# The expert stage opens with 13 tiles of the first five pairs

## What was changed

Thirteen tiles (FIRST) are formed from the tokens of the first five pairs alone. Their blocks are chosen, sorted and read out during the eighth pair's slots (new uses first0, first1 and first2 of the transpose banks). The four slots behind these, which held the last PV, output projections, ranks, lists and the one sort, are gone as slots: their parts are placed between the products of tiles 0 to 10 (route_products on TensorE, routing_work on VectorE). The rest of the places are ordered after that, in tiles 7 to 10, for tile 13 on. These 13 tiles are unrolled. One expert matrix fewer is split during attention (EARLY is 7) and one more in the tiles; gathered rows and their transposes get buffers of their own, and the two halves of a down product share one PSUM bank, which leaves the two transpose banks to the routing. The number of tiles stays 39. The diff, cut to its core:

```diff
 SINGLES = PLACES - 2 * WIDE
 TILES = WIDE + SINGLES
+FIRST_PAIRS = 5
+FIRST = (FIRST_PAIRS * TOK * TOPK - EXPERTS * (TOK - 1) + TOK - 1) // TOK
+REST = PLACES - 2 * FIRST
 MAT = 2048
 MATS = 2 * EXPERTS
-EARLY = PAIRS
+EARLY = PAIRS - 1
+SHARED = PAIRS
 LATE_MATS = MATS - EARLY
 W_SCALE = 32.0
...
-def ranks_at_once(i):
-    return isinstance(i, int) and PAIRS - 1 <= i <= PAIRS
+def made(i):
+    return not isinstance(i, int) or 0 <= i < EARLY
 SPLIT_USES = ("z", "p0", "p1", "xn", "x2")
-LIST_USES = ("list0", "list1", "last0", "last1")
+LIST_USES = ("list0", "list1", "last0", "last1", "last_ranks")
+TABLE_USES = ("first0", "first1", "first2", "table0", "table1", "table2")
 def bank_uses(i, group):
+    if isinstance(i, int) and i == PAIRS:
+        return (["z", "p0", "p1"], ["z"], ["ranks", "x2"],
+                ["logits", "last_ranks", "list0", "list1", "last0", "last1", "table0", "table1", "table2"])[group]
     uses = []
     if real(i, group - 2):
         uses.append("z")
@@ -91,16 +97,14 @@
         uses.append("logits")
     if group == 3 and real_pair(i, -2):
         uses += ["list0", "list1"]
-    if group == 3 and ranks_at_once(i):
-        uses.append("ranks")
-    if group == 3 and isinstance(i, int) and i == PAIRS:
-        uses += ["last0", "last1"]
     if group == 0 and real_pair(i, 1):
         uses.append("xn")
-    if group == 0 and real_pair(i, -2) and not ranks_at_once(i - 1):
+    if group == 0 and real_pair(i, -2):
         uses.append("ranks")
     if group == 2 and real_pair(i, -1):
         uses.append("x2")
+    if isinstance(i, int) and i == PAIRS - 1 and group < 3:
+        uses.append(f"first{group}")
...
+        gathered = rows_in
...
-        up_bank, down_bank, xt_bank, table_bank = bank[0:4], bank[4:6], bank[6], bank[7]
-        sort_bank, sorted_bank = bank[0], bank[1]
+        up_bank, xt_bank = bank[0:4], bank[6]
+        down_bank = [bank[7][:, sub * D:(sub + 1) * D] for sub in range(2)]
...
+            def counts_and_lists(i, g, kind, number):
+                dst = open_t(i, g, kind)
+                pe.wait_ge(split_done, 3 * number + 3)
+                pe.wait_ge(const16_ready, 9)
+                pe.matmul(dst[:, 0:1], pick_wide[:, :, :].rearrange("p e j -> p (e j)"), ones[:, 0:1],
+                          start=True, stop=False, skip_group_check=True)
+                pe.matmul(dst[:, 0:1], base_row[:, :, :].rearrange("p e j -> p (e j)"), ones[0:1, 0:1],
+                          start=False, stop=True, skip_group_check=True)
+                for k, source in enumerate((list_id, list_gate)):
+                    last = pe.transpose(dst[:, (k + 1) * P:(k + 2) * P], source[:, :], ident[:, :])
+                last.then_inc(t_full, 1)
+            def first_order(i, g):
+                dst = open_t(i, g, "first1")
+                pe.wait_ge(table_math, 1)
+                pe.matmul(dst[:, 0:1], before[:, :], full[:, :], start=True, stop=True).then_inc(t_full, 1)
+            def last_order(i, g):
+                dst = open_t(i, g, "table1")
+                pe.wait_ge(table_math, FLAGS_LEFT)
+                pe.matmul(dst[:, 0:2], before[:, :], flags[:, 0:2], start=True, stop=True)
+                pe.matmul(dst[:, 2:3], ones[:, :], flags[:, 0:1], start=True, stop=True).then_inc(t_full, 1)
+            def sort(i, g, kind, width, step):
+                dst = open_t(i, g, kind)
+                pe.wait_ge(table_math, step)
+                for k in range(2):
+                    pe.matmul(dst[:, k * width:(k + 1) * width], list_t[:, k, :], one_hot_f[:, 0:width], start=True, stop=True)
+                pe.matmul(dst[0:1, 2 * width:3 * width], half_col16[:, :], one_hot[:, 0:width],
+                          start=True, stop=True).then_inc(t_full, 1)
...
+            z_transpose(PAIRS, 0)
             gathered_transpose(0)
+            p_transpose(PAIRS, 0, 0)
+            p_transpose(PAIRS, 0, 1)
+            wo(PAIRS, 0)
+            pe.wait_ge(table_read, 1)
             expert, base = base_of(0)
-            for q in range(4):
-                up_product(0, q, expert, base)
-                if q >= 2:
-                    down_product(0, q - 2, base)
+            pe.wait_ge(k_read, 2 * STEPS)
+            pe.wait_ge(v_ready, STEPS)
+            up_product(0, 0, expert, base)
+            pv(PAIRS, 0)
+            up_product(0, 1, expert, base)
+            z_transpose(PAIRS, 1)
+            up_product(0, 2, expert, base)
+            wo(PAIRS, 1)
             gathered_transpose(1)
+            up_product(0, 3, expert, base)
+            down_product(0, 0, base)
+            down_product(0, 1, base)
+            def route_products(t, side):
+                if (t, side) == (1, 0):
+                    ranks(PAIRS, 2)
+                if (t, side) == (1, 1):
+                    dst = open_t(PAIRS, 2, "x2")
+                    pe.wait_ge(x2n_done, 2 * PAIRS)
+                    x_transpose(dst, x2n, t_full)
+                if (t, side) == (2, 1):
+                    logits(PAIRS, 3)
+                if (t, side) == (4, 0):
+                    ranks(PAIRS, 3, "last_ranks")
+                if (t, side) == (4, 1):
+                    lists(PAIRS, 3, "list0", 0)
+                    lists(PAIRS, 3, "list1", 1)
+                if (t, side) == (6, 1):
+                    lists(PAIRS, 3, "last0", 0)
+                    lists(PAIRS, 3, "last1", 1)
+                if (t, side) == (7, 1):
+                    counts_and_lists(PAIRS, 3, "table0", 1)
+                if (t, side) == (8, 1):
+                    last_order(PAIRS, 3)
+                if (t, side) == (10, 0):
+                    sort(PAIRS, 3, "table2", REST, LAST_SORT)
...
+                if isinstance(t, int):
+                    route_products(t, 0)
...
+            last_base = base
+            for t in range(1, FIRST):
+                last_base = tile(t, last_base)
+            pe.wait_ge(table_read, 2)
...
+                    if isinstance(t, int) and (t, q) == (3, 1):
+                        act.wait_ge(routing, ROUTE_STEPS * (PAIRS - 1) + (ROUTE_SHIFTED - 1))
+                        act.activation(weight[:, :, :], shifted[:, :, :], ACT.Exp, scale=1.0 / W_SCALE).then_inc(gates_exped, 1)
...
+            def first_flags(i, g):
+                src = trans_bank[t_bank(i, g, "first0")]
+                dve.wait_ge(t_full, t_use(i, g, "first0") + 1)
+                dve.tensor_tensor(full[:, :], src[:, 0:1], first_starts[:, :], ALU.is_gt).then_inc(table_math, 1)
+                dve.tensor_copy(list_t[:, :, :].rearrange("p n r -> p (n r)"), src[:, P:3 * P]).then_inc(t_lo_done, 1)
+            def first_places(i, g):
+                dve.wait_ge(t_full, t_use(i, g, "first1") + 1)
+                dve.scalar_tensor_tensor(out=first_at[:, :], in0=trans_bank[t_bank(i, g, "first1")][:, 0:1], scalar=1.0,
+                                         in1=full[:, :], op0=ALU.add, op1=ALU.mult).then_inc(t_lo_done, 1)
+                dve.wait_ge(t_lo_done, t_use(i, g, "first1") + 1)
+                table_step(2, dve.tensor_scalar(one_hot_f[:, 0:2 * FIRST], place_row[:, 0:2 * FIRST], first_at[:, :], None, ALU.is_equal))
+                dve.tensor_copy(one_hot[:, 0:2 * FIRST], one_hot_f[:, 0:2 * FIRST]).then_inc(table_math, 1)
+            def first_sorted(i, g):
+                src = trans_bank[t_bank(i, g, "first2")]
+                dve.wait_ge(t_full, t_use(i, g, "first2") + 1)
+                dve.tensor_scalar(place_id[:, 0:2 * FIRST], src[:, 0:2 * FIRST], -1.0, None, ALU.add).then_inc(sorted_ready, 1)
+                dve.tensor_copy(place_gate[:, 0:2 * FIRST], src[:, 2 * FIRST:4 * FIRST]).then_inc(sorted_ready, 1)
+                dve.tensor_copy(table[:, 0:FIRST], src[0:1, 4 * FIRST:6 * FIRST].rearrange("p (t a) -> p t a", a=2)[:, :, 0]
+                                ).then_inc(table_read, 1)
+                dve.wait_ge(sorted_ready, 2)
+                dve.wait_ge(table_read, 1)
+                dve.engine_nop().then_inc(t_lo_done, 1)
...
+            def routing_work(t, q):
+                if (t, q) == (1, 2):
+                    for number in range(9, 16):
+                        route(PAIRS, 2, number)
+                if (t, q) == (1, 3):
+                    for number in range(16, ROUTE_STEPS + 2):
+                        route(PAIRS, 2, number)
+                if (t, q) == (2, 0):
+                    t_low(PAIRS, 2, "x2", x2t_hi[:, :, :].rearrange("p c (b t) -> p c b t", b=2),
+                          x2t_lo[:, :, :].rearrange("p c (b t) -> p c b t", b=2))
+                if (t, q) == (3, 0):
+                    last_routes(range(1, 4))
+                if (t, q) == (3, 1):
+                    last_routes(range(4, 7))
+                if (t, q) == (3, 2):
+                    last_routes(range(7, 9))
+                    dve.wait_ge(t_full, t_use(PAIRS - 1, 3, "list1") + 1)
+                    find_rows(dve, PAIRS - 2, 0, 4)
+                if (t, q) == (3, 3):
```

(180 more changed lines are left out.)

285 lines of the change are left out of this document (159 added, 126 removed).

## The program it belongs to

```python
def _L0_xattn_ref(qx, kx, vx, maskPAD, ...):
    q = (qx @ WQ_w.T + WQ_b) ...; k = (kx @ WK_w.T + WK_b) ...; v = (vx @ WV_w.T + WV_b) ...
    scores = einsum('bhqd,bhkd->bhqk', q, k) / sqrt(DK)
    scores = where(maskPAD == 0, -2 ** 15 + 1, scores)
    z = einsum('bhqk,bhkd->bhqd', softmax(scores), v)
    return z @ WO_w.T + WO_b

def _L0_ffn_ref(x, router_w, up_w, down_w):
    routing_weights = softmax(einsum('bsd,de->bse', x, router_w))
    topk_weights, topk_indices = top_k(routing_weights, 4)
    topk_weights = topk_weights / sum(topk_weights)
    h = gelu(einsum('bsd,edh->bseh', x, up_w))
    expert_outputs = einsum('bseh,ehd->bsed', h, down_w)
    return sum(topk_weights * take(expert_outputs, topk_indices))

x = x + _L0_xattn_ref(_layernorm(x), ctx, ctx, mask, ...)
x = x + _L0_ffn_ref(_layernorm(x), router_w, up_w, down_w)
```

## Baseline

| | before |
|---|---|
| device time, median of 3 runs | 830.98 us (830.32 to 832.74) |
| the profiled execution's own time | 832.22 us |
| its span in the trace | 830.5 us |
| TensorE matmul busy | 723.5 us (87%) |
| VectorE busy | 478.2 us (58%) |
| ScalarE busy | 462.0 us (56%) |
| GpSimd busy | 337.1 us (41%) |
| mean granted clock of TensorE | 0.953 |

### One profiled run, no edit

How to read it: one execution, slowest core, us unless ns; L and a number is a source line. 1 busy time by engine, 2 the same in 40 slices (tenths; PEclk the granted TensorE clock), 3 DMA queues, 4 the chain that set the end, 5 groups by cost and what they waited for, 6 DMA issues and landing times.

```text
span 830.5 us, 22708 instructions
## 1 busy us (share of the span) xinstructions
PE 723.5 (87%) x7281; PEld 623.8 (75%) x7282; DVE 478.2 (58%) x1434; ACT 462.0 (56%) x1184; POOL 337.1 (41%) x361
## 2 busy tenths in 40 slices
PE   5889989897979897742599999999999999999986
PEld 4678878786868786531488888888888888888774
DVE  4757888878787888866244444444533334333332
ACT  4567778686867676711265655556544444444432
POOL 3103127273736362710335444454444455443432
PEclk9899999999999999955699999999999999999999
DMA  8302121212121110102134433443223333222321
GB/s 298 115 2 71 53 84 39 82 38 83 38 82 38 57 38 1 39 1 76 39 90 101 91 93 95 101 89 52 43 44 51 51 51 44 41 48 33 52 34 20
DMA packets 31657, 51.82 MB, mean 62 GB/s; under 512 B 4128, under 2 KB 26400, under 8 KB 29440
## 3 DMA queue, kind: packets, MB, share of 16 engines
q0 software_dynamic: 13632, 18.62, 13.5%
q1 hardware_dynamic: 16976, 25.32, 9.1%
q10 hardware_dynamic: 1008, 7.34, 2.7%
HBM read 37.77 MB, written 13.50 MB: 62 GB/s over the span
## 4 chain that ended last, share of the span: by engine, by line
PE 66%; DVE 18%; issue 8%; ACT 5%; DMA 1%; DVEq 1%; SPq 0%; POOL 0%; POOLq 0%; ACTq 0%
PE bank L485 20%; PE bank L486 19%; PE bank L487 18%; PE bank L531 3%; PE bank L525 2%; DVE rows L1075 2%; PE bank L501 2%; DVE probs L1042 2%; DVE pt L1025 2%; PE bank L517 1%; DVE bn L1063 1%; ACT pt L844 1%; DVE zt_lo L1025 1%; DVE lead L1118 1%; DVE v_lo L1052 1%
## 5 line engine op out<-in xcount | busy, mean ns | idle before, releaser
L1408 DVE TENSOR_TENSOR pt<-probs 128x512 f16<-128x512 f32 (+1 forms) x156 | 100.6, 645 | 247.7 <-ACT probs L977 247.7
L1603 POOL DMA_INDIRECT out<-y_rows,place_id x71 | 115.6, 1628 | 207.4 <-DVE y_rows L1427 183.4
L976 ACT ACTIVATE probs<-bank 128x512 f16<-128x512 f32 (+1 forms) x156 | 87.3, 560 | 189.2 <-PE bank L487 189.2
L485 PE MATMUL bank<-v_hi,e_w 128*128 128x256 f16 (+1 forms) x624 | 163.6, 266 | 10.7 <-issue 5.8
L487 PE MATMUL bank<-v_hi,e_w 128*128 128x256 f16 (+1 forms) x624 | 163.6, 265 | 0.0
L486 PE MATMUL bank<-v_lo,e_w 128*128 128x256 f16 (+1 forms) x624 | 163.1, 265 | 0.0
L485 PE MATMUL bank<-e_w,probs 128*128 x568 | 155.3, 273 | 4.3 <-DVE y_rows L1427 3.8
L486 PE MATMUL bank<-e_w,probs 128*128 x568 | 155.3, 273 | 0.0
L487 PE MATMUL bank<-e_w,pt 128*128 x568 | 154.8, 273 | 0.0
L835 ACT ACTIVATE probs<-probs,low 128x128 f32<-128x128 f32 x256 | 99.6, 394 | 7.4 <-DVE low L1042 7.2
L1592 POOL DMA_INDIRECT rows<-normed,place_id x71 | 72.8, 1026 | 53.6 <-issue 44.8
(11 more groups left out here) (213 smaller groups left out, 1732.7 us busy)
## 6 DMA issues: line engine op xcount, KB each, us to landing
stage<-in_expert_w SPq DMA_DIRECT2D x9, 1024.0 KB, 4.8
stage<-in_expert_w ACTq DMA_DIRECT2D x7, 1024.0 KB, 5.0
e_w<-in_attn_w SPq DMA_DIRECT2D x3, 768.0 KB, 8.3
x_in<-in_x SPq DMA_DIRECT2D x8, 256.0 KB, 4.5
ctxt<-in_ctx_t SPq DMA_DIRECT2D x8, 256.0 KB, 2.6
x_res<-in_x SPq DMA_DIRECT2D x8, 256.0 KB, 2.9
out<-x SPq DMA_DIRECT2D x8, 256.0 KB, 2.2
normed<-rows SPq DMA_DIRECT2D x8, 256.0 KB, 2.2
```

Source lines behind the costliest of these rows:

```text
L485: pe.matmul(dst, left_hi, right_hi, start=first, stop=False, skip_group_check=check)
L976: act.activation(act_hi[:, q, :, 0:width], flat, ACT.Gelu_apprx_tanh, scale=1.0 / W_SCALE).then_inc(gelu_hi_done, 1)
L1408: dve.tensor_tensor(act_lo[:, q, :, 0:width], act_f[:, q % 2, :, 0:width], act_hi[:, q, :, 0:width], ALU.subtract).then_inc(act_ready, 1)
L1603: pool.indirect_dma_start(out=out_flat, out_offset=bass.IndirectOffsetOnAxis(ap=place_id[:, places(t) + sub:places(t) + sub + 1], axis=0), ...
```

## On the chip

The edit saved 4.9% of the run time.

The changed kernel takes 790.58 us (median of 4 runs, 787.8 to 792.25) against 830.74 us before: a ratio of 0.9509, 95% interval 0.9477 to 0.954, or 40.2 us less. The profiled execution of the changed kernel is its fastest one (787.8 us, span 786.1 us), so the two traces differ by more, 830.5 - 786.1 = 44.4 us.

What follows compares the result with a forecast made beforehand. TensorE was taken to starve along a chain of small steps between attention and the first expert product; covering it with tiles saves 47 us and gives back 14: 831 - 47 + 14 = 798 us, range 786 to 813.

Steps and rivals of the forecast that it cites:

- 47 us of covered idle time: From attention's last scalings (349.48 us) to the first expert product (405.71 us): 56.2 us shrink at best to 9.5, saving 47 us.
- 14 us given back: Costs set against the 47 us saved: interleaving tile 0, VectorE's routing work, table loads and the first order.
- 9.5 us of TensorE's own work: From 350 to 400 us TensorE is busy 16.2 us at clocks of 0.50 to 0.67, about 9.5 us at full clock.
- 6 us for placing the last product of attention's probabilities and values (PV) and the output projections inside tile 0: Tile 0: interleaved PV, transposes and output projections each wait for VectorE and ScalarE, partly at low clock, costing about 6 us.
- 5 us of VectorE's routing: Between the steps feeding the down products: two passes of VectorE's routing and their waits cost TensorE perhaps 5 us.
- 1 us of ScalarE's table loads: The exponential between GELUs needs table loads of 1.28 us on a ScalarE with room, costing say 1 us.
- 2 us for the first order during attention: In the last pair's slots: the first order adds about 2 us.
- The strongest way to slower: Interleaved waits hold five tiles at half clock, about 10 us more each; time ends near 838 us; slower given 0.04.

## Afterwards

### Why the prediction was right

The forecast was 798 us, 33 us less: 47 us of covered idle time, less 14 us given back. The direction and the main mechanism were right. The gain was 40.2 us; the 47 us came out close although what is left of the stretch is not what the prediction took it for, and the terms given back were mis-sized.

- **The covered idle time is the cause.** Before, TensorE crept from 344.1 us (last attention scores) to 424.0 us (first read-out of a gated down product, that of tile 0), 79.9 us, through the end of attention, the last pairs' routing, the sort and the first gather. After, the same distance is 33.0 us. It is shown by undoing it: with the routing taken out of the tiles and run as one block the kernel took 812.4 us, with the end of attention put ahead of tile 0 it took 798.1 us, and with both 821.5 us, so that 30.9 of the 40.2 us hang on cover alone. The two parts add up nearly (21.8 + 7.5 us). Of the other 9.3 us the first gather is a part: it no longer waits for the order of all places (TensorE waited 6.1 us for it before, and no such wait is left with nothing covered).
- **47 us, the idle stretch shrunk to 9.5 us of TensorE's own work: close, and partly by luck.** With the clock of each window the work before comes to 10.0 us rather than 9.5. The first expert product came at 360.22 us, 45.5 us earlier than 405.71 us. But what is left ahead of it is not that work: TensorE was busy 5.46 us from 350 to 360 us at a clock of 0.66 and waited 2.22 us for the first gather, which was issued at 351.89 us. Much of the work moved into the tiles: the routing alone shows up there as 4.0 us of TensorE's busy time.
- **6 us for placing the last product of attention's probabilities and values (PV) and the output projections inside tile 0: too large.** From the first expert product to the first gated rows it took 424.0 - 405.71 = 18.3 us before and 377.6 - 360.22 = 17.4 us after, so against the kernel before it cost nothing: tile 0 no longer starts at half clock, as it did from 405.71 to about 410 us. Against the two kernels in which tile 0 ran alone (15.9 and 16.0 us, three to four of them at half clock) it cost about 1.5 us, or some 3 us without that slow start (an estimate, half of the time at half clock taken off). TensorE's only listed wait on another engine in it was 0.6 us.
- **5 us of VectorE's routing and 1 us of ScalarE's table loads passed on to TensorE: somewhat too large.** From the first gated read-out to the last the tiles took 393.6 us with the routing outside and 401.5 us with it inside. Of these 7.9 us about 4.0 us are TensorE's own routing matmuls (busy time of 389.4 us against 385.4 us), and 3.9 us are added idle time (12.1 us against 8.2 us), which is what the 6 us stood for. It gathers in tiles 3 and 4, where two table loads of 1.28 us delay a GELU and the seventh pair's row matching follows (VectorE's comparison of list places with all row numbers, 16 operations). With the matching of the last two pairs done twice, TensorE's longest wait there grew by the full 2.7 us of the added operations, so VectorE has no slack in those tiles; in tile 5 the added matching was nearly hidden. With the exponential replaced by a copy, so that nothing is loaded there, that wait fell from 1.30 to 0.20 us, but the kernel took 791.5 us, no less.
- **2 us for the first order during attention: about right in size.** The last pair's slots, from its first scores to its last, took 29.8 us before and 31.6 to 32.8 us in all seven kernels with the new attention. Which of its new parts does it was not tried alone.
- **Missed: about 6 us that the change gains over the tiles.** With the routing out of the way the stretch from the first gated read-out to the last took 393.6 us against 399.5 us before; TensorE's idle time in it fell from 11.9 to 8.2 us, and its busy time from 387.6 to 385.4 us with as many matmuls. The diff also moves VectorE's gated read-out ahead of part of the splitting of a weight matrix in each tile that splits one (not in the cut shown above); putting the old order back cost 2.9 us in the tiles and 4.1 us in the median. The rest, about 3 us, may be the fewer loop turns of the unrolled tiles (TensorE's waits without a releaser in the trace were 17 in 5.8 us before and 10 in 3.4 us with the routing outside), but that is argued, not shown, and the cause of the shorter busy time stays open.

The strongest way to slower, tiles held at half clock by waits on VectorE, did not come: from 378 to 500 us of the changed kernel's trace every window shows a clock of 1.00. Doubling the matching shows what it looks like: one wait of 4.0 us, and 0.61 in the four microseconds after it.

Of the exponential between two GELUs, the Trainium skill ("ScalarE: Activation LUTs", section "Table sets: the hidden batching unit") says that activations should be batched by table set, as each switch of sets is a load. This trace agrees: a load of 1.28 us at 401.11 us for the exponential and another at 402.63 us for the next GELU. That batching them would shorten this kernel no run shows.

### What to carry to other kernels

When a serial chain of small steps stands between two dense stages, look for a part of the second stage that needs only what was ready earlier, and run the chain inside it; the gain is bounded by the idle time of the busy engine, and the clock it loses there comes on top. Then read what the added steps meet: in a tile whose helper engine is already late they cost their full length, in one with room almost nothing. And check the order of the steps on the helper engine: freeing the bank that the next product waits for goes first.

### What the runs showed of the hardware

After a wait of 4.05 us in dense work TensorE's granted clock was at half (0.50 from 421 to 424 us in the run with the row matching done twice) and at 1.00 again from 425 us; after the wait of 1.30 us in the changed kernel it stayed at 1.00. But it also fell to 0.50 from 425 to 428 us in the run without the table loads, after short waits of 1.08 and 0.69 us, and in the changed kernel, after the same pair of waits (1.08 and 0.65 us), it did not. So two executions can differ by a microsecond or two after nearly the same waits. The changed kernel's four executions spread from 787.8 to 792.25 us; how much of that such falls make up is not shown.
